# An attention and mixture-of-experts block on one core: slot rows prefilled by GpSimd, and the expert loop run by pairs of pages with deeper rings

## The diff under test

Two parts. First, the fills are issued by GpSimd, behind its one operation for the statistics of image 0: 18 DMAs of 18 pages each (all of `x2t`), nine of even number, a wait for them, a rewrite of the default targets, and nine of odd number. ScalarE issues none. Second, the expert loop: `pages_in` holds nine groups (36 pages, one round) and `ybuf` 36 tiles, transposes, both copies of ScalarE and the waits go by pairs of pages, three pairs ahead; the last matmul uses four banks of PSUM in turn (before two), the middle one two; SyncE loads the pages a round ahead and the chunks with them.

```diff
...
-    UN = 12
+    UN = 36
+    FILLS = -(-NPAGE // TPB)
     PG = 4
     LOG_PAGE, LOG_PG = 7, 2
...
-    slots_d = nc.dram_tensor("slots_dram", (-(-NPAGE // UN) * UN * PAGE, ROW), F32, kind="Internal").ap()
+    slots_d = nc.dram_tensor("slots_dram", (FILLS * TPB * PAGE, ROW), F32, kind="Internal").ap()
     y_d = nc.dram_tensor("y_dram", (NA + UN * PAGE, C), F32, kind="Internal").ap()
...
-            iota(x2t[:, 0:UN, C], [[1, UN]], base=NA, channel_multiplier=UN, **small).then_inc(tails_set, 1)
-            ms(x2t[:, 0:UN, C + 3], -1.0).then_inc(tails_set, 1)
+            iota(x2t[:, :, C], [[1, TPB]], base=NA, channel_multiplier=TPB, **small).then_inc(tails_set, 1)
+            ms(x2t[:, :, C + 3], -1.0).then_inc(tails_set, 1)
...
+            def prefill():
+                pool.wait_ge(tails_set, 2)
+                pool.wait_ge(x_loaded[1], 16)
+                for half in range(2):
+                    if half:
+                        pool.wait_ge(prefilled, 16 * (FILLS // 2))
+                        iota(x2t[:, :, C], [[1, TPB]], base=NA + TPB * PAGE, channel_multiplier=TPB, **small).then_inc(tails_set, 1)
+                        pool.wait_ge(tails_set, 3)
+                    for f in range(half, FILLS, 2):
+                        pool.dma_start(slots_d[f * TPB * PAGE:(f + 1) * TPB * PAGE, :].rearrange("(p g) n -> p (g n)", p=P),
+                                       x2t[:].rearrange("p g n -> p (g n)")).then_inc(prefilled, 16)
+
             def front(i, p, both):
                 pool.wait_ge(var_ready, i + 1)
                 nc.gpsimd.tensor_tensor(sv[0][:, 3, :], sv[0][:, 2, :], mhalf[:], ALU.pow).then_inc(rstd_ready, 1)
+                if not both:
+                    prefill()
                 if both:
                     second(i - 1)
@@ -605,13 +619,7 @@
         @block.scalar
         def _(act):
             act.wait_ge(const_ready, NCONST)
-            act.wait_ge(tails_set, 2)
             act.wait_ge(w_loaded, NW)
-            for p in range(2):
-                act.wait_ge(x_loaded[p], 16)
-            for g in range(0, NPAGE, UN):
-                act.dma_start(slots_d[g * PAGE:(g + UN) * PAGE, :].rearrange("(p g) n -> p (g n)", p=P),
-                              x2t[:, 0:UN, :].rearrange("p g n -> p (g n)")).then_inc(prefilled, 16)
...
-        XR = 4
+        RIN = NT // PAGE * TOPK // PG
+        XP = 3
+        AHEAD = 3
         RP = NT // PAGE * TOPK
         ROUNDS = -(-NPAGE // RP)
         CK = 6
         CR = NT // P // CK
-        assert UN == PG * RING and UN % XR == 0 and RP % UN == 0 and NPAGE % PG == 0 and RP >= E
...
-        pages_in = sb("pages_in", [P, RING, PG, ROW])
-        xT = sb("xT", [P, XR, CH, P])
-        key = sb("key", [P, XR, CH + 1, HID])
-        hT = sb("hT", [P, XR, P])
+        pages_in = sb("pages_in", [P, RIN, PG, ROW])
+        xT = sb("xT", [P, XP, 2, CH, P])
+        key = sb("key", [P, XP, 2, CH + 1, HID])
+        hT = sb("hT", [P, XP, 2, P])
         ybuf = sb("ybuf", [P, UN, C])
         y_to = sb("y_to", [P, UN], U32)
-        second = sb("second", [P, RING, PG])
-        part = sb("part", [P, RING, 2, PG])
-        weight = sb("weight", [P, RING, PG])
+        second = sb("second", [P, RIN, PG])
+        part = sb("part", [P, RIN, 2, PG])
+        weight = sb("weight", [P, RIN, PG])
         y_in = sb("y_in", [P, CK, CR, TOPK * C])
         o_out = sb("o_out", [P, CK, CR, C])
...
-        pages_loaded = [sem(f"pages_loaded{r}") for r in range(RING)]
+        pages_loaded = [sem(f"pages_loaded{r}") for r in range(RIN)]
...
+            def all_sent(j):
+                for u in range(UN):
+                    sp.wait_ge(y_sent[u], sends(j, 0))
+                sp.sem_inc(sp_passed, 1)
+
             def turn(j, pages, b):
-                groups = pages // PG
-                for q in range(groups):
-                    if q >= RING or not (isinstance(j, int) and j == 0):
-                        sp.wait_ge(y_kept, j * RP + (q * PG + PG - UN))
+                for q in range(pages // PG):
+                    if not (isinstance(j, int) and j == 0):
+                        sp.wait_ge(y_kept, (j - 1) * RP + (q * PG + PG))
                         sp.sem_inc(sp_passed, 1)
                     d = slots_d[bass.ds(j * (RP * PAGE) + q * PG * PAGE, PG * PAGE), :]
-                    sp.dma_start(pages_in[:, q % RING], d.rearrange("(p g) n -> p g n", p=P)).then_inc(pages_loaded[q % RING], 16)
-                    if b is not None and q >= RING:
-                        if q == RING:
-                            for u in range(UN):
-                                sp.wait_ge(y_sent[u], sends(j, 0))
-                            sp.sem_inc(sp_passed, 1)
-                        load_chunk(b, q - RING, isinstance(b, int) and b == 0)
-                if b is not None:
-                    for c in range(max(groups - RING, 0), CK):
-                        load_chunk(b, c, isinstance(b, int) and b == 0)
-
-            rounds(sp, turn)
+                    sp.dma_start(pages_in[:, q], d.rearrange("(p g) n -> p g n", p=P)).then_inc(pages_loaded[q], 16)
+                    if b is not None and q < CK:
+                        if q == 0:
+                            all_sent(j - 1)
+                        load_chunk(b, q, isinstance(b, int) and b == 0)
+
+            turn(0, RP, None)
+            turn(1, RP, None)
+            turn(2, RP, None)
+            turn(3, RP, 0)
+            with sp.Fori(4, ROUNDS - 1) as j:
+                turn(j, RP, j - 3)
+            turn(ROUNDS - 1, NPAGE - RP * (ROUNDS - 1), ROUNDS - 4)
+            all_sent(ROUNDS - 1)
+            for c in range(CK):
+                load_chunk(B - 2, c, False)
             for u in range(UN):
                 sp.wait_ge(y_sent[u], 16 * len(range(u, NPAGE, UN)))
             sp.sem_inc(sp_passed, 1)
@@ -1107,61 +1125,67 @@
             pe.wait_ge(keys_centred, 4)
             pe.wait_ge(vals_loaded, 16)
-            def transpose(j, u):
-
-                if u % PG == 0:
-                    pe.wait_ge(pages_loaded[u // PG % RING], sends(j, u) + 16)
-                for c in range(CH):
-                    last = nc.tensor.transpose(bank[u % 2][:, c * P:(c + 1) * P],
-                                               pages_in[:, u // PG % RING, u % PG, c * P:(c + 1) * P], ident[:])
+            def transpose(j, k):
+
+                if k % 2 == 0:
+                    pe.wait_ge(pages_loaded[k // 2 % RIN], (j + k // (RP // 2)) * 16 + 16)
+                for h in range(2):
+                    for c in range(CH):
+                        last = nc.tensor.transpose(bank[k % 2][:, (h * CH + c) * P:(h * CH + c + 1) * P],
+                                                   pages_in[:, k // 2 % RIN, k % 2 * 2 + h, c * P:(c + 1) * P], ident[:])
                 last.then_inc(page_turned, 1)
-            def up(j, u):
-
-                pe.wait_ge(page_kept, j * RP + (u + 1))
-                for c in range(CH):
-                    last = nc.tensor.matmul(bank[2 + u % 4][:, 0:P], key[:, u % XR, c:c + 2, :], xT[:, u % XR, c, :],
-                                            start=(c == 0), stop=(c == CH - 1))
+            def up(j, k):
+
+                pe.wait_ge(page_kept, j * (RP // 2) + (k + 1))
+                for h in range(2):
+                    for c in range(CH):
+                        last = nc.tensor.matmul(bank[2 + k % 2][:, h * P:(h + 1) * P], key[:, k % (RP // 2) % XP, h, c:c + 2, :],
+                                                xT[:, k % (RP // 2) % XP, h, c, :], start=(c == 0), stop=(c == CH - 1))
                 last.then_inc(hid_ready, 1)
-            def down(j, u, e):
-
-                pe.wait_ge(hT_kept, j * RP + (u + 1))
-                if u >= 2 or not (isinstance(j, int) and j == 0):
-                    pe.wait_ge(y_kept, j * RP + (u - 1))
-                nc.tensor.matmul(bank[6 + u % 2][:, 0:C], hT[:, u % XR, :], vals_sb[:, bass.ds(e, 1), :],
-                                 start=True, stop=True).then_inc(y_ready, 1)
+            def down(j, k, es):
+
+                pe.wait_ge(hT_kept, j * (RP // 2) + (k + 1))
+                for h in range(2):
+                    if k >= 2 or not (isinstance(j, int) and j == 0):
+                        pe.wait_ge(y_kept, j * RP + (2 * k + h - 3))
+                    nc.tensor.matmul(bank[4 + (2 * k + h) % 4][:, 0:C], hT[:, k % XP, h, :], vals_sb[:, bass.ds(es[h], 1), :],
+                                     start=True, stop=True).then_inc(y_ready, 1)
             def turn(j, pages, b):
                 if isinstance(j, int) and j == 0:
-                    for u in range(4):
-                        transpose(j, u)
-                        if u >= 1:
-                            up(j, u - 1)
+                    for k in range(AHEAD):
+                        transpose(j, k)
+                        if k >= 1:
+                            up(j, k - 1)
                 more = pages == RP
```

(86 more changed lines are left out.)

## The program it belongs to

```python
x = x + _L0_conv_ref(_ln_c(x), Wq, bq, Wk, bk, Wv, bv, gamma)   # q, k: 32 channels, v: 256
#   energy_H, energy_W = q.k along the column and along the row of each pixel
#   att = softmax(concat(energy_H, energy_W)); gamma * (v.att_H + v.att_W)
t = _to_tokens(x)                                  # 8 x 2304 tokens of 256
t = t + _L0_ffn_ref(_ln_t(t), expert_sel, keys, values)
#   sel = sigmoid(xt @ expert_sel.T); sel_val, sel_idx = top_k(sel, 2)
#   h = relu(xt @ keys[e])    keys: 32 x 256 x 64
#   out = sum over the two chosen e of sel_val * (h @ values[e])   values: 32 x 64 x 256
x = _from_tokens(t, x)
```

## The kernel as it stood

| | before |
|---|---|
| median of the runs | 1689.66 us (1688.88 to 1692.69) |
| the profiled execution | 1695.9 us, span 1694.2 us |
| TensorE matmul busy | 1283.1 us (76%) |
| VectorE busy | 882.0 us (52%) |
| ScalarE busy | 678.3 us (40%) |
| GpSimd busy | 661.4 us (39%) |
| moved by DMA | 257.88 MB, mean 152 GB/s |
| fills of the slots | 27 DMAs of 1560 KB |
| page loads, chunk loads, chunk stores | 80 of 520 KB, 48 of 768 KB, 48 of 384 KB |

### One profiled run, no edit

One profiled execution on the slowest core, in us unless ns is written; L12 is line 12 of the kernel. 1 busy time (PEld: TensorE's weight loads), 2 busy tenths in 40 slices (PEclk: granted clock), 3 DMA queues, 4 the chain that ended last, 5 costly groups with the idle time before them and its releaser, 6 DMA issues. The chain is left out here.

```text
span 1694.2 us, 28647 instructions
## 1 busy us (share of the span) xinstructions
PE 1283.1 (76%) x9604; PEld 1103.2 (65%) x9605; DVE 882.0 (52%) x2584; ACT 678.3 (40%) x1619; POOL 661.4 (39%) x655
## 2 busy tenths in 40 slices
PE   4027978978969978969979979940499888888882
PEld 3017858858858758858858858730388777777772
DVE  4031485584584485584585584550454544545553
ACT  0043354354264254363354354300165555555551
POOL 4000012513513412513512512617177766657663
PEclk9566997987988997997987987955799999999996
DMA  5992011211212211211211201202666988889898
GB/s 199 423 421 103 29 56 46 99 57 62 83 57 71 76 56 41 105 57 51 94 56 47 99 1 62 83 10 104 160 209 216 335 303 300 324 309 341 309 322 312
DMA packets 68562, 257.88 MB, mean 152 GB/s; under 512 B 15440, under 2 KB 19888, under 8 KB 61872
## 3 DMA queue, kind: packets, MB, share of 16 engines
q1 hardware_dynamic: 28464, 114.04, 20.9%
q0 software_dynamic: 29184, 80.32, 12.7%
q10 hardware_dynamic: 10800, 62.01, 8.9%
HBM read 113.51 MB, written 142.66 MB: 151 GB/s over the span
## 5 line engine op out<-in xcount | busy, mean ns | idle before, releaser
L342 POOL DMA_INDIRECT slots_dram<-x2t,slot x288 | 284.3, 987 | 490.8 <-DVE slot L842 397.9
L1093 POOL DMA_INDIRECT y_dram<-ybuf,y_to x320 | 309.6, 967 | 178.9 <-DVE ybuf L1222 104.0
L1222 DVE SCALAR_TENSOR_TENSOR ybuf<-bank,weight,pages_in 128x256 f32<-128x256 f32 x320 | 152.1, 482 | 173.0 <-PE bank L1132 172.9
L1132 PE MATMUL bank<-vals_sb,hT 128*128 x640 | 204.3, 402 | 39.9 <-DVE ybuf L1222 18.2
L1123 PEld LDWEIGHTS bank<-xT,key 128*128 128x128 f32 x1280 | 199.4, 197 | 18.0 <-ACT xT L1159 0.5
L1123 PE MATMUL bank<-xT,key 128*128 128x128 f32 x1280 | 200.5, 281 | 0.2 <-ACT xT L1159 0.2
L490 PE MATMUL bank<-QK 98*96 98x96 f32 x384 | 67.2, 331 | 159.1 <-DVE QK L906 142.7
L564 PE MATMUL bank<-PT,XT 96*128 96x96 f32 x1536 | 182.5, 274 | 0.0
L564 PEld LDWEIGHTS bank<-PT,XT 96*128 96x128 f32 x1536 | 177.9, 192 | 0.0
L490 PEld LDWEIGHTS bank<-QK 98*96 98x96 f32 x384 | 57.0, 237 | 184.7 <-issue 103.2
L1164 ACT ACTIVATE hT<-bank 64x128 f32<-64x128 f32 x320 | 86.4, 270 | 151.2 <-PE bank L1123 149.4
(11 more groups left out here) (170 smaller groups left out, 2123.3 us busy)
## 6 DMA issues: line engine op xcount, KB each, us to landing
slots_dram<-x2t ACTq DMA_DIRECT2D x27, 1560.0 KB, 37.0
pages_in<-slots_dram SPq DMA_DIRECT2D x80, 520.0 KB
y_in<-y_dram SPq DMA_DIRECT2D x48, 768.0 KB, 8.4
XB<-in_x SPq DMA_DIRECT2D x8, 2304.0 KB, 8.3
out_dram<-o_out ACTq DMA_DIRECT2D x48, 384.0 KB, 4.4
R<-rsum_row SPq DMA_DIRECT2D x8, 1152.0 KB, 6.6
y_dram<-ybuf,y_to POOLq DMA_INDIRECT x320
slots_dram<-x2t,slot POOLq DMA_INDIRECT x288
```

Source lines behind the costliest of these rows:

```text
L342: nc.gpsimd.indirect_dma_start(out=slots_d, out_offset=bass.IndirectOffsetOnAxis(ap=slot[:, t, k:k + 1], axis=0), in_=x2t[:, t, :], in_off ...
L1093: nc.gpsimd.indirect_dma_start(out=y_d, out_offset=bass.IndirectOffsetOnAxis(ap=y_to[:, u % UN:u % UN + 1], axis=0), in_=ybuf[:, u % UN, : ...
L1132: nc.tensor.matmul(bank[6 + u % 2][:, 0:C], hT[:, u % XR, :], vals_sb[:, bass.ds(e, 1), :], start=True, stop=True).then_inc(y_ready, 1)
L1222: stt(ybuf[:, u % UN, :], bank[6 + u % 2][:, 0:C], weight[:, r, u % PG:u % PG + 1], pages_in[:, r, u % PG, 0:C], ALU.mult, ALU.add).then_i ...
```

## Timing with the edit

Faster: a run takes 4.7% less time than it did.

| | before | after |
|---|---|---|
| median of the runs | 1689.66 us | 1613.02 us (1604.92 to 1615.30) |
| ratio | | 0.9531, 95% interval 0.9476 to 0.9586 |
| span of the profiled execution | 1694.2 us | 1613.6 us |
| load of the keys (phase two begins) | 1190.6 us | 1139.6 us |
| first scatter of an output page | 1222.2 us | 1170.4 us |

What follows compares the result with a forecast made beforehand. The prediction took ScalarE's issuing of the fills early on, and short rings in the expert loop, to bound the kernel: 1690 - 62 + 6 - 28 = 1606 us, with a range of 1578 to 1640 us.

Steps and rivals of the forecast that it cites:

- ScalarE's release: Ahead of image 0's attention: with GpSimd issuing the fills, ScalarE is free at once, taking about 62 us off the path.
- What is given back: At image 0: small round trips meeting full DMA queues and a late last fill return about 6 us, an estimate.
- The loop's amount: Expert loop: deeper rings and four banks remove TensorE's waits, 28 us in 300 or 40 over the loop; 28 counted.
- The loop's cap: In the expert loop: removing all waits would ask DMA for 0.97 of its time, so 40 us was cut to 28.
- The rival: Image 0 and loop: slow fills cancel the 62 us, page loads delay output scatters; about 1700 us, chance 0.02.

## Review

### Why the prediction was right, and where its reasons were wrong

**The measured cause.** The medians differ by 76.6 us and the two traces by 80.6. Of the latter, 51.0 us come from ScalarE being freed of the fills, and 29.6 from the rings of 36 pages and outputs, which took away the waits between GpSimd's scatters. With the fills by GpSimd and the old loop the kernel took 1638.5 us, 52 us less than before; with the new loop and the 18 fills by ScalarE 1665.0 us, 25 us less.

**ScalarE's release, right.** The prediction took 62 us off the path, since ScalarE's first work stood at 103.88 us behind 27 fills that it issued itself, and TensorE stood for it. After, it stands at 40.11 us, 63.8 us earlier (2.3 us of it because the work ahead of it ended earlier in this trace). In the kernel before it was the issuing that held ScalarE: 27 issues without a wait between them, 69.83 us. With the 18 larger fills given back to ScalarE the first work stood at 96.45 us and the kernel took 1665.0 us; there 18.8 us were issuing and 43 us the wait for the first nine fills to land, which in the changed kernel falls to GpSimd (49.6 us), idle at that time. The fills run as before at 423 GB/s. The Trainium skill, "Trainium Kernel Development and Optimization", Key Constraints, says that DMAs issued from SyncE, ScalarE and GpSimd all run on the same 16 engines, so that issuing from several saves only issue time. The trace agrees: the rate is the same before and after, and what the kernel before loses on ScalarE is issue time.

**What is given back, under-sized.** The prediction allowed 6 us for small transfers in full queues and a late last fill; 63.8 - 51.0 = 12.8 us were given back. The last fill cost nothing: it had landed by 148.4 us, and the first token is written to `x2t` at 162.1. The round trip of the row maxima alone went from 9.54 us to 19.42 us, since it now runs amid the fills: 9.9 us. 63.8 - 9.9 = 53.9 us, and the first scatter of image 0's tokens comes 53.6 us earlier (227.06 us, before 280.63). Another 2.6 us are lost up to the start of phase two. With the fills on ScalarE 4.7 us are lost over the same stretch (2.1 us earlier than before at that scatter, 2.6 later at phase two), so this is not the price of GpSimd issuing them; its cause stays open.

**The loop's amount, near; its means, in part wrong.** The prediction read 28 us of TensorE's waits in 300 us, for pages and for a bank, put them down to short rings, and counted on nine groups of pages, 36 outputs and four banks to remove them. With deep rings but page-by-page work and two banks, the kernel took 1609.8 us, like the changed one. So the pairs and the four banks bring no time here that these runs can tell: they took away the last 10 us of gaps between scatters, and the scatters grew by 7 us. Without the deep rings the pairs cost: 1726.8 us, 88 us more than with the old loop, and TensorE waits 141.9 us for pages in place of 28.6; by the program's order, it asks for them further ahead than a ring of 12 can hold them. The prediction did not name this dependence.

**The loop's cap, the step that failed.** The prediction held that no engine was saturated in the loop, and cut 40 us to 28 because all of it would ask DMA for 0.97 of its time. DMA is not the cap. With two thirds of the loads for the additions left out (DMA share 0.83 in place of 0.92, 282 GB/s in place of 341) the scatters took 419.0 us, against 419.8. The cap is GpSimd. It had seemed to have room, with 70.48 us busy in 100, but each scatter of 0.96 us is followed by 0.30 us that are not counted as busy, and 320 x 1.26 us is 403 us. Before the change 43 us of real waits stood between the scatters; after, none: the longest gap is 0.32 us. The gain was 43 us less 14 us by which the scatters themselves grew (323.6 us in sum, before 309.6): 29 us. They grew because 34 of them, before 5, began just behind an addition on VectorE and were stretched by it, 16.5 us over in sum, before 2.6. This cap is read from the gaps of the traces; no run made the scatters cheaper. Uncut, the waits that the prediction read, 28 us in 300, come to 42 us over the 448.8 us of the scatters, near the 43 that went; what was missing was the growth of the scatters, not DMA's limit. That the cap came out at 28 us was luck.

**The rival, not seen.** The prediction gave a 2% chance to slow fills and delayed scatters at about 1700 us. The 18 fills took GpSimd 0.53 us each to issue in the median, and with up to nine page loads in flight no scatter started more than 0.32 us behind the end of the one ahead of it.

**What did not bound the loop.** VectorE waits 112.1 us in the changed loop for chunks to land, the longest new wait, and the chain of waits goes through it. With the additions four pages later the kernel took 1609.9 us, but the waits stayed (97.7 us), so that run shows only that their place does not matter. That they cost nothing is shown by GpSimd, which had its next output ready each time within 0.32 us. An engine that runs ahead of the one that sets the pace waits somewhere.

### What to carry to other kernels

A queue of large DMAs should not be issued by an engine that has work next; hand it to one that is idle then, and look at which small round trips now run amid it. For an engine that issues scatters, add the gap between two of them to its busy time before you call it free: in the kernel before, scatters were busy for 309.6 of 448.8 us (69%), and with 0.30 us behind each it is 91%. Look-ahead and ring size are one decision; work by pairs with a ring of 12 cost 88 us, and with a ring of 36 nothing.

### What the runs showed of the hardware

Scatters are stretched by VectorE's additions. In the changed loop 34 of the 320 took more than 1.0 us, 16.5 us over the usual 0.96 in sum, and every one of them ran beside an addition of `y_in` (both inputs in SBUF) that had begun first. Wherever it began, such a scatter ended 1.78 to 1.81 us after the start of the addition. One that began more than 0.8 us behind that start took at most 0.02 us longer; in the kernel before 25 of the 30 that began during an addition were of this kind. One that began 0.02 us behind an addition took its 0.96 us, and there the addition took 1.01. Cuts of the timeline:

```profile
1314.62 0.96 DVE L1257 TENSOR_TENSOR o_out<-y_in 128x768 f32<-128x768 f32 x1 [4.91 <-DMA y_in<-y_dram]
1314.68 1.73 POOL L1111 DMA_INDIRECT y_dram<-ybuf,y_to  x1 [0.30 <-issue]
...
1416.56 0.96 POOL L1111 DMA_INDIRECT y_dram<-ybuf,y_to  x1 [0.30 <-issue]
1416.60 0.96 DVE L1257 TENSOR_TENSOR o_out<-y_in 128x768 f32<-128x768 f32 x1 [1.50 <-DMA y_in<-y_dram]
```

The scatter that began 0.06 us behind the addition took 0.77 us longer than usual. The addition that began 0.04 us behind a scatter took its usual 0.96 us, and so did the scatter. The Trainium skill, "SBUF — State Buffer", Who interferes with whom, says that a VectorE instruction with two SBUF inputs contends with a GpSimd instruction that reads SBUF; its Summary adds that the second one to issue is blocked until the first finishes. The trace agrees for a scatter behind an addition (1.73 us). For an addition behind a scatter the measurement says otherwise: it is not blocked (0.96 us).

ScalarE's issues of the fills slow down to the pace at which the fills land. Its 27 issues took 0.387 us at the least and 9.041 us at the most, 69.83 us in all: the first twelve 13.6 us, the fifteen behind them 56.2 us, 3.75 us for each, and the fills land 3.85 us apart in the mean. Nine fills of 2340 KB, with none ahead of them, took GpSimd 5.01 us to issue and ScalarE 9.6 us.
